# Summing the rows of one token over a lot of eight experts, with three scatter-adds in flight at once

## The diff under test

The matrices now cover a whole lot: each of its three tiles gets the sum over all rows of the same token in this tile and the later ones (`later`), so nine products per lot stand in place of six. A row whose token stands earlier anywhere in the lot gets an index past the bound (`BEYOND`), and the scatter-add skips it. No token then stands twice among the rows that a lot adds, and the three scatter-adds of a lot are issued one behind the other; the wait is for those of the lot before. The buffers of the experts' output, of the sums and of the matrices hold two lots.

```diff
+def later(c):
+    return range(c, LOT)
+BEYOND = 2 * T
...
-            def combine(t):
-                lot, c = divmod(t, PER_LOT)
-                pe.wait_ge(same_ready, t + 1)
-                pe.wait_ge(y2_copied, LOT * lot + c + 2)
...
-                for b in overlaps(c):
-                    last = mm([bSM, bCS][t % 2][:, 0:D], same[:, t % 4, b - c], y2[:, b],
-                              start=(b == c), stop=(b == c + 1))
-                last.then_inc(out_ready, 1)
+            def combine(lot, c, pairs):
+                t = PER_LOT * lot + c
+                dst = [bSM, bCS, bSM][c]
+                pe.wait_ge(y2_copied, LOT * lot + pairs[-1] + 1)
...
+                for b in pairs:
+                    last = mm(dst[:, 0:D], same(t, b), y2(LOT * lot + b), start=(b == c), stop=(b == LOT - 1))
+                if pairs[-1] == LOT - 1:
+                    last.then_inc(out_ready, 1)
+
+            def combine_step(p):
+                lot, b = divmod(p, LOT)
+                if b == 0 and lot > 0:
+                    combine(lot - 1, 2, (2, 3))
+                if lot == TT // PER_LOT:
+                    return
+                if b == 1:
+                    combine(lot, 0, (0, 1))
+                    combine(lot, 1, (1,))
+                elif b > 1:
+                    combine(lot, 0, (b,))
+                    combine(lot, 1, (b,))
...
             def copy_out(t):
+                lot, c = divmod(t, PER_LOT)
                 act.wait_ge(out_ready, t + 1)
-                if t >= 4:
-                    act.wait_ge(scattered, 16 * (t - 3))
-                fn(oc[:, t % 4], [bSM, bCS][t % 2][:, 0:D], ACT.Copy).then_inc(oc_ready, 1)
+                if lot > 1:
+                    act.wait_ge(scattered, 16 * PER_LOT * (lot - 1))
+                fn(oc(t), [bSM, bCS, bSM][c][:, 0:D], ACT.Copy).then_inc(oc_ready, 1)
...
             def scatter(t):
+                lot = t // PER_LOT
                 pool.wait_ge(oc_ready, t + 1)
                 pool.wait_ge(sidx_ready, t + 1)
-                if t > 0:
-                    pool.wait_ge(scattered, 16 * t)
+                if lot > 0:
+                    pool.wait_ge(scattered, 16 * PER_LOT * lot)
...
                 nc.gpsimd.indirect_dma_start(out=out[:, :],
                                              out_offset=bass.IndirectOffsetOnAxis(ap=sidxi[:, t:t + 1], axis=0),
-                                             in_=oc[:, t % 4], in_offset=None, compute_op=ALU.add
-                                             ).then_inc(scattered, 16)
+                                             in_=oc(t), in_offset=None, compute_op=ALU.add,
+                                             bounds_check=T, oob_is_err=False).then_inc(scattered, 16)
             issued = 0
-            for t in range(TT):
-                lead = XRING + LOT * (t // PER_LOT) + t % PER_LOT + 3
-                for i in range(issued, min(ET, lead)):
+            for lot in range(TT // PER_LOT):
+                lead = min(ET, XRING + LOT * (lot + 1))
+                for i in range(issued, lead):
                     gather(i)
-                issued = max(issued, min(ET, lead))
-                scatter(t)
+                issued = lead
+                for c in range(PER_LOT):
+                    scatter(PER_LOT * lot + c)
...
             def same_token(t):
                 lot, c = divmod(t, PER_LOT)
-                ts(eq, token_row(t), tokP[:, t:t + 1], None, ALU.is_equal).then_inc(eq_ready, 1)
...
-                for b in overlaps(c):
-                    last = ts(same[:, t % 4, b - c], token_row(t), tokT[:, LOT * lot + b:LOT * lot + b + 1],
-                              member[:, 2 * c + b - c:2 * c + b - c + 1], ALU.is_equal, ALU.mult)
+                stt(eqs[:, 0:(c + 1) * P], lot_row(lot, 0, c + 1), tokP[:, t:t + 1], ahead[:, (2 - c) * P:],
+                    ALU.is_equal, ALU.mult, accum_out=cnt[:, t:t + 1]).then_inc(cnt_ready, 1)
...
+                for b in later(c):
+                    last = ts(same(t, b), lot_row(lot, c, c + 1), tokT[:, LOT * lot + b:LOT * lot + b + 1],
+                              None, ALU.is_equal)
                 last.then_inc(same_ready, 1)
-                v.tensor_tensor_reduce(out=eqs, in0=eq, in1=strict[:], scale=1.0, scalar=0.0,
-                                       op0=ALU.mult, op1=ALU.add, accum_out=cnt[:, t:t + 1]).then_inc(cnt_ready, 1)
...
-                tt(sidxi[:, t:t + 1], sidx[:, t:t + 1], spare[:], ALU.add).then_inc(sidx_ready, 1)
+                stt(sidxi[:, t:t + 1], cnt[:, t:t + 1], float(BEYOND), tokP[:, t:t + 1], ALU.mult, ALU.add
+                    ).then_inc(sidx_ready, 1)
```

More of the change, by code:

```diff
@@ L121, in build @@
         rank_rev = sb("rank_rev", [P, L])
-        spare_i = sb("spare_i", [P, 1], I32)
-        spare = sb("spare", [P, 1])
         zrow = sb("zrow", [P, ROW])
@@ L208, in build @@
         tokP = sb("tokP", [P, TT])
-        beyond = sb("beyond", [P, TT])
         wgu = sb("wgu", [P, KEPT, 2, 2, KD, F])
@@ L213, in build @@
         cnt = sb("cnt", [P, TT])
-        sidx = sb("sidx", [P, TT])
         sidxi = sb("sidxi", [P, TT], I32)
-        member = sb("member", [P, 2 * PER_LOT])
         flat, used = {"g": g[:].rearrange("p a h l -> p (a h l)"), "sz": sz[:].rearrange("p a h l -> p (a h l)"),
@@ L239, in build, with lot_row, y2, oc @@
             down_w.append(part(2 * D, home, F).rearrange("p (e d) -> p e d", e=2))
[L241 to L245, removed]
+        y2_homes = [acc[:].rearrange("p n (m d) -> p (n m) d", d=D),
+                    part(LOT * D, "front").rearrange("p (n d) -> p n d", d=D)]
+        oc_homes = [cth[:].rearrange("p n (m d) -> p (n m) d", d=D),
+                    part((2 * PER_LOT - 4) * D, "sz").rearrange("p (n d) -> p n d", d=D)]
+        same_homes = [Wt[:].rearrange("p n h q -> p (n h) q"), csT[:].rearrange("p n h q -> p (n h) q"),
+                      bd[:].rearrange("p n (a h) q -> p (n a) (h q)", a=2)]
+        eqs = S[:].rearrange("p n a q -> p (n a q)")
+        ahead = dskip_diag[:].rearrange("p h q -> p (h q)")[:, 0:PER_LOT * P]
         place = sq[:].rearrange("p n h q -> p (n h) q")
         rowP = [Ex[:].rearrange("p n h q -> p (n h q)"), xd[:].rearrange("p n h q -> p (n h q)"),
-                datri[:].rearrange("p n h q -> p (n h q)")]
-        def token_row(t):
-            return rowP[t // 8][:, (t % 8) * P:(t % 8 + 1) * P]
+                datri[:].rearrange("p n h q -> p (n h q)"), part(2 * PER_LOT * P, "sz")]
+        def lot_row(lot, lo=0, hi=PER_LOT):
+            return rowP[lot // 2][:, (lot % 2 * PER_LOT + lo) * P:(lot % 2 * PER_LOT + hi) * P]
+        def y2(i):
+            return y2_homes[i // LOT % 2][:, i % LOT]
+        def oc(t):
+            n = t % (2 * PER_LOT)
+            return oc_homes[0][:, n] if n < 4 else oc_homes[1][:, n - 4]
+        def same(t, b):
+            lot, c = divmod(t, PER_LOT)
+            n = lot % 2 * 9 + (0, LOT, 2 * LOT - 1)[c] + b - c
+            return same_homes[n // 8][:, n % 8]
         bTR = bank("bTR")
@@ L318, in build @@
             S_("ht_ready"), S_("ht_copied"), S_("down_ready"), S_("y2_copied"))
[L319 to L323, removed]
+        place_ready, tokp_ready, packed_ready = S_("place_ready"), S_("tokp_ready"), S_("packed_ready")
+        row_ready, row_copied = S_("row_ready"), S_("row_copied")
+        cnt_ready, sidx_ready, same_ready = S_("cnt_ready"), S_("sidx_ready"), S_("same_ready")
         out_ready, oc_ready = S_("out_ready"), S_("oc_ready")
@@ L779, in token_rows @@
                     pe.wait_ge(row_copied, r - 1)
-                for u in range(4):
+                for u in range(PER_LOT):
+                    t = PER_LOT * r + u
                     last = mm([bSM, bCS][r % 2][:, u * P:(u + 1) * P],
-                              tokP[:, 4 * r + u:4 * r + u + 1].to_broadcast([P, P]), ident[:], start=True, stop=True)
+                              tokP[:, t:t + 1].to_broadcast([P, P]), ident[:], start=True, stop=True)
                 last.then_inc(row_ready, 1)
@@ L801, in down @@
                 last.then_inc(down_ready, 1)
-            def combine(t):
-                lot, c = divmod(t, PER_LOT)
-                pe.wait_ge(same_ready, t + 1)
-                pe.wait_ge(y2_copied, LOT * lot + c + 2)
[L808 to L811, removed]
-                for b in overlaps(c):
-                    last = mm([bSM, bCS][t % 2][:, 0:D], same[:, t % 4, b - c], y2[:, b],
-                              start=(b == c), stop=(b == c + 1))
-                last.then_inc(out_ready, 1)
+            def combine(lot, c, pairs):
+                t = PER_LOT * lot + c
+                dst = [bSM, bCS, bSM][c]
+                pe.wait_ge(y2_copied, LOT * lot + pairs[-1] + 1)
+                if pairs[0] == c:
+                    pe.wait_ge(same_ready, t + 1)
+                    if c == 2:
+                        pe.wait_ge(oc_ready, t - 1)
+                    elif lot > 0:
```

(69 more changed lines are left out.)

## The computation

```python
slot = jnp.where(valid, pos, CAP)                       # an expert's first CAP tokens
buf = jnp.zeros((E, CAP + 1, H)).at[se, slot].set(x[tok])[:, :CAP]
h = silu(einsum('ech,ehf->ecf', buf, w_gate)) * einsum('ech,ehf->ecf', buf, w_up)
out = einsum('ecf,efh->ech', h, w_down)
gathered = out[se, minimum(pos, CAP - 1)] * valid[:, None]
return segment_sum(gathered * w, tok, num_segments=Tn)  # added to x and the shared expert
```

## Where the time went without the edit

| | before |
|---|---|
| time, median of 3 | 762.15 us (759.2 to 765.25) |
| profiled execution, its own time | 759.95 us |
| its span in the trace | 757.8 us |
| busy PE / DVE / ACT / POOL | 605.8 / 524.7 / 292.4 / 266.6 us |
| scatter-adds on the chain that ended last | 9% of the span |

### One profiled run, no edit

One profiled execution on the slowest core, in us unless ns is written; L12 is line 12 of the kernel. 1 busy time (PEld: TensorE's weight loads), 2 busy tenths in 40 slices (PEclk: granted clock), 3 DMA queues, 4 the chain that ended last, 5 costly groups with the idle time before them and its releaser, 6 DMA issues.

```text
span 757.8 us, 11343 instructions
## 1 busy us (share of the span) xinstructions
PE 605.8 (80%) x3217; PEld 406.5 (54%) x3217; DVE 524.7 (69%) x1606; ACT 292.4 (39%) x704; POOL 266.6 (35%) x278
## 2 busy tenths in 40 slices
PE   3768798999988989998988999897985099778740
PEld 2326466556655755665575566555763076445420
DVE  1644748896897889689788968978688946434510
ACT  3344443454553444454434445441311035323420
POOL 4132434333432432343243243333212052546532
PEclk9988998899999989999998999998896589888985
DMA  9100100102101010210111020017015049875422
GB/s 288 27 0 1 63 1 1 36 1 91 35 1 61 31 35 0 90 32 3 48 43 35 0 90 7 0 44 231 0 53 167 35 135 271 195 198 110 73 29 28
DMA packets 37360, 49.09 MB, mean 65 GB/s; under 512 B 4064, under 2 KB 32448, under 8 KB 37184
## 3 DMA queue, kind: packets, MB, share of 16 engines
q1 hardware_dynamic: 32320, 40.17, 17.5%
q0 software_dynamic: 4992, 8.39, 6.3%
HBM read 34.63 MB, written 12.88 MB: 63 GB/s over the span
## 4 chain that ended last, share of the span: by engine, by line
DVE 38%; PE 28%; issue 14%; DMA 12%; ACT 5%; POOL 2%; DVEq 1%; ACTq 0%; POOLq 0%; SPq 0%
DMA out_y<-cth,sidxi 9%; PE bR L598 8%; DVE acc L1347 6%; PE bR L604 3%; DMA g<-rows,idxT 3%; DVE dtv L1326 2%; DVE first L1564 2%; DVE keys L1567 2%; DVE acc L1350 2%; PE bY L554 2%; DVE sc L1457 2%; PE bR L632 2%; PE bSEG L508 1%; DVE xr L1296 1%; PE bY L555 1%
## 5 line engine op out<-in xcount | busy, mean ns | idle before, releaser
L598 PE MATMUL bR<-front 128*128 128x512 f32 x288 | 153.0, 668 | 26.1 <-DVE acc L1350 24.3
L598 PEld LDWEIGHTS bR<-front 128*128 128x128 f32 x288 | 56.0, 209 | 86.0 <-issue 49.7
L1160 POOL TENSOR_TENSOR xc<-cth,acc 128x512 f32<-128x512 f32 x40 | 51.1, 1277 | 144.7 <-ACT cth L886 144.0
L1347 DVE SCALAR_TENSOR_TENSOR acc<-bR,cw,acc 128x511 f32<-128x511 f32 x80 | 59.7, 746 | 22.3 <-ACT acc L879 19.3
L1167 POOL TENSOR_TENSOR sq<-sq 128x256 f32<-128x256 f32 x32 | 23.6, 736 | 117.5 <-ACT sq L953 117.5
L1256 POOL DMA_INDIRECT out_y<-cth,sidxi x24 | 38.3, 1595 | 63.1 <-ACT cth L1073 32.7
L554 PE MATMUL bY<-xc,dskip_diag 128*128 128x128 f32 x256 | 54.4, 296 | 0.9 <-ACT csT L929 0.9
L604 PE MATMUL bR<-wout,g 128*128 128x256 f32 x224 | 51.4, 389 | 1.7 <-DVE ms L1416 1.7
L555 PE MATMUL bY<-Wt,xd 128*128 128x128 f32 x256 | 51.1, 283 | 0.0
L1151 POOL TENSOR_TENSOR Wt<-Ex,cbm 128x512 f32<-128x512 f32 x32 | 42.3, 1322 | 18.3 <-issue 16.8
L1244 POOL DMA_INDIRECT g<-rows,idxT x32 | 31.3, 979 | 47.0 <-issue 43.6
(11 more groups left out here) (246 smaller groups left out, 1361.4 us busy)
## 6 DMA issues: line engine op xcount, KB each, us to landing
rows<-xr SPq DMA_DIRECT2D x8, 640.0 KB, 3.3
front<-in_x SPq DMA_DIRECT2D x8, 512.0 KB, 3.6
xres<-in_x SPq DMA_DIRECT2D x8, 512.0 KB, 6.1
out_y<-yo SPq DMA_DIRECT2D x8, 512.0 KB, 4.9
wgu<-in_w_gate SPq DMA_DIRECT2D x12, 192.0 KB, 4.0
wgu<-in_w_up SPq DMA_DIRECT2D x12, 192.0 KB, 4.4
wdr<-in_w_down SPq DMA_DIRECT2D x12, 192.0 KB, 5.4
front<-in_w_gate SPq DMA_DIRECT2D x10, 192.0 KB, 4.5
```

Source lines behind the costliest of these rows:

```text
L598: last = mm(dst[:], win[:, k, m * P:(m + 1) * P], xnT[:, k, :], start=(k == 0), stop=(k == KD - 1))
L1160: tt(xc[:, par, c], cth[:, n % 2], acc[:, n % 2], ALU.mult).then_inc(xc_ready, 1)
L1347: stt(a[:, k:L], src[:, 0:L - k], cw[:, c, 3 - k:4 - k], a[:, k:L], ALU.mult, ALU.add).then_inc(conv_step, 1)
```

## A guess before measuring

It took the kernel to be bound by 24 scatter-adds, each awaiting the previous landing. With three per wait, last pair at 706 us plus 15 us gives a 721 us span, plus 4.35 us makes 725 us, range 714 to 740 us.

## Timing with the edit

The edit saved 5.5% of the run time.

The changed kernel takes 720.63 us (median of 4 runs, 719.58 to 726.18) against 762.61 us; the ratio is 0.945, with a 95% interval of 0.9415 to 0.9484. The profiled execution took 720.54 us, its span is 718.8 us.

What follows compares the result with a forecast made beforehand.

Steps and rivals of the forecast that it cites:

- What bound the kernel: Expert stage: 24 scatter-adds, each issued after the previous landing, 5.3 us apart, set the end; three per wait ends that.
- The forecast price of a lot: Scatter-add chain with three per wait: 3 x 1.9 us issue plus 2 us landing, some 8 us in place of 14.
- The rival: GpSimd: index bound makes each scatter-add 4.3 us to issue, busy to 768 us, time 772 us; slower by over 1%: 0.04.
- Skipping the repeated rows: DMA engines, 0.89 busy from 640 to 660 us: skipping takes some of that load away; no size given.
- The pace of the two engines left: Expert stage: GpSimd 10.8 us a lot, 87 us for eight; TensorE 2.9 us a pair, last of 32 at 706 us.
- The added products: Sums over a lot: the added products and comparisons are small beside the other limits; no time given.
- The sum: Whole kernel: last pair starts at 706 us, 15 us to the end, span 721 us, plus 4.35 us, time 725 us.
- the difference between time and span: Final addition to the 721 us span: 4.35 us, by which the median exceeded the span before the change.
- The DMA engines: Weights, gathers and scatter-adds: 0.89 busy from 640 to 660 us, a close limit, finishing near 700 us.

## Review

### Why the prediction was right, and where steps missed

**What bound the kernel: right.** The prediction said that the wait of each of the 24 scatter-adds for the landing of the one before (its rows written) set the end, and that issuing three per wait would take it off the path. That is the cause of the 42 us. With the change otherwise whole, one wait per scatter-add put back, the kernel took 770.3 us (one run), and its expert stage 159.3 us; the stage takes 112.7 us with three per wait and 151.1 us in the kernel before. The forecast price of a lot (eight experts in four pairs, three scatter-adds) in this chain, some 8 us in place of 14, is borne out as well: where GpSimd had to wait for landings, in a run with three of the nine sum products left out, the last two lots, with no gathers between them, started 8.22 us apart.

**The rival: it did not come about.** The other side was that the index bound makes a scatter-add dear to issue, at 4.3 us each. With the bound alone in the kernel before, GpSimd's median issue was 1.59 us, as without it.

**Skipping the repeated rows: a term that turned out to be nothing.** The prediction let the skip take some load off the DMA engines. With repeated rows sent to spare rows, all of them moved, and three scatter-adds per wait, the stage took 112.8 us, no longer than with the skip. With the skip alone in the kernel before, the ratio was 0.9973 (0.9942 to 1.0003). A scatter-add in a quiet stretch is 3.77 us from issue to landing with all 128 rows and 3.72 us with the repeated ones skipped. The first 1.55 us of it are GpSimd's issue, so some 2.2 us are left that hardly depend on the rows moved. The Trainium skill, in "DMA: Bandwidth & Descriptors", section "Anatomy of one DMA", puts a fixed 2.0 us on a DMA issued from GpSimd, most of it the wait for the target memory's receipt. The 2.2 us behind the issue are close to that; what they consist of no run shows. The sum over a lot keeps the result whole with three scatter-adds in flight, since no token then stands in two of them. The Trainium skill, in "DMA: Bandwidth & Descriptors", section "Rules for kernel authors", says that an accumulate reads its destination and writes it later, so that another accumulate's write to the same bytes in between is lost. No run here shows that.

**The pace of the two engines left: near, and closer to each other than forecast.** The prediction gave GpSimd 10.8 us a lot and TensorE an estimated 2.9 us a pair, 11.6 us a lot. Measured are 10.98 us and 10.99 us. GpSimd runs its three scatter-adds and four gathers with 0.30 us between any two, and TensorE passes the 32 pairs from 615.6 to 701.9 us, 2.78 us a pair. That tie fits why the gain stops at 42 us: with three of nine sum products per lot left out, TensorE was busy 93.1 us of the stage in place of 101.4, yet the stage fell by 3.2 us alone, while GpSimd's lots still took 10.8 to 11.1 us, all but one.

**The added products: a term put at nothing.** The prediction called the three more sum products of a lot small and gave them no term. Those 8.3 us of TensorE's busy time, some 1 us a lot, are their size. That the forecast did not come out short is luck: the 2.9 us a pair, an estimate, was 0.1 us too high with them included.

**The sum.** The last pair of experts was forecast to start at 706 us and started at 701.9; from there to the end 15 us were forecast and 16.9 measured, as the down product, sums and copies took 6.7 us in place of 5; and 4.35 us were added for the difference between time and span, which was 1.8 us. The errors of -4, +2 and -2.5 us, which cancel in part, make the 4.4 us between 725 and 720.6. The third was avoidable: it compared the median with the span of one execution, where that execution's own time stood only 2.15 us above its span.

**The DMA engines: a step that missed.** The prediction had them finish near 700 us and stand close to the limit. After the change they show a busy share of 0.98 to 1.05 from 636 to 666 us, but only 0.49 from 676 to 686 us; the last weights were asked for at 668.7 us. They did not set the pace, not even when the repeated rows were moved as well: TensorE waited for no gather in either trace.

**Where the gain came from.** The prediction argued from the end of the trace, where the scatter-adds trailed the experts, and only said of the pairs that the scatter-adds blocked TensorE there. At the end the gain is 16.2 us: from the last pair's gate products to the end the kernel before took 757.8 - 724.7 = 33.1 us, now 16.9. The larger part, 22.1 us, lies among the pairs themselves (108.4 us before, 86.3 after). A copy that waited for a landing held ScalarE, which held TensorE (12.8 us in all), and gathers issued late behind the scatter-adds held it too (7.4 us). One such place in the chain before, from the landing over the copy of a sum (L1073) and the next copy (L1053) to the down product (L799):

```profile
673.04 6.02 DMA out_y<-cth,sidxi
...
679.15 0.04 ACT cth L1073
...
679.69 0.28 ACT g L1053
...
680.02 1.12 PE bY L799 x4
```

In such stretches TensorE's granted clock was lower as well: busy for 6.55 and 5.81 of 10 us, it was granted 0.75 and 0.66 on average, between its levels of 0.50 (1.2 GHz) and 1.00 (2.4 GHz). The windows of the two traces (busy us of PE, PEld, DVE, ACT, POOL; granted clock, DMA share, GB/s) show it. Before:

```profile
646.00:656.00 10.00, 6.55 (x35) 4.01 (x36) 2.92 (x16) 2.89 (x10) 5.21 (x5) 0.75 0.84 187
...
676.00:686.00 10.00, 5.81 (x25) 3.07 (x23) 2.79 (x15) 2.68 (x10) 3.89 (x4) 0.66 0.62 168
```

After:

```profile
646.00:656.00 10.00, 10.00 (x72) 7.31 (x73) 6.19 (x34) 5.18 (x18) 8.17 (x7) 1.00 1.00 278
...
676.00:686.00 10.00, 10.00 (x70) 7.17 (x70) 6.05 (x32) 5.07 (x18) 8.17 (x7) 1.00 0.49 84
```

How much of the 22.1 us is waiting and how much the lower clock no run separates. An estimate from the traces: the 20.2 us of waiting (12.8 + 7.4) are gone; the kernel with six sum products per lot runs as many products in the stage as the kernel before, at a mean granted clock of 0.92 against 0.83, in 93.1 us of TensorE's busy time against 102.1, so some 9 us go to the clock; and the added products take 8.3 us back. That makes 20.9 of the 22.1 us.

### What to carry to other kernels

When a chain of small DMAs each waits for the landing of the one before, count the waits: 24 scatter-adds started 5.3 us apart on average and were this kernel's limit. Merging work so that three can be in flight was worth 42 us, while moving less in each was worth nothing that could be measured. Then lay what is left side by side per lot of work, here GpSimd's 10.98 us and TensorE's 10.99 us: where two engines tie, cutting one of them gives back little (3.2 us of the stage for 8.3 us of TensorE's work). And look beyond the tail that such a chain leaves: a copy that waits for a landing on an in-order engine also holds whatever stands behind it.

### What the runs showed of the hardware that was not expected

An indirect scatter-add with an index bound takes GpSimd as long to issue as one without: a median of 1.59 us with the bound alone added to the kernel before and 1.57 us in the changed kernel, against 1.59 us. The rows skipped save bytes (8.39 to 6.97 MB on GpSimd's queue), but neither issue time nor, in a quiet stretch, the landing (3.72 against 3.77 us). Nor do they save packets: the queue has 4,992 either way, and in the whole trace 1,396 more are under 512 B (5,460 against 4,064). At 1 KB a row the bytes saved are about 1,390 rows, so each skipped row seems to leave a small packet behind.
